# One phase for the MoE outputs, the gate logits and the first delta pieces

### What is the reference?

```python
# end of the first MoE: two routed rows per token plus the shared experts, norm, residual
x = x + layernorm(w1 * y_slots[slot1] + w2 * y_slots[slot2] + y_shared)
# front of the second mixer
xn = layernorm(x)
q, k, v = (silu(causal_conv4(xn @ W)) for W in (Wq, Wk, Wv))
alpha, beta = sigmoid(xn @ Wa + ba), sigmoid(xn @ Wb + bb)
# then, step by step along the 512 tokens of a batch
err = S @ k - v
S   = alpha * S - beta * outer(err, k)
o   = S @ q
```

### What was edited?

`phase_moe_out` and `phase_gates` become one phase, in which the twelve pieces of delta's round 0 are made too. The loop over batches is written out. The buffers of gathered rows, shared rows and x are doubled, so that loads run up to two batches ahead; the gathers read the slot numbers in place. The two scaling passes of the norms go from VectorE to ScalarE. A batch's gate logits are made as soon as its XT is there. Three pieces go with each batch after the first batch's XT, on three PSUM banks; a piece's root stands ahead of the norms on ScalarE, and its taps fill places between the norm steps on VectorE. `phase_delta` takes over weights, taps, heads and XT (four of its buffers now lie in XT), starts at round 0 with no clearing of four full buffers ahead of it, and builds its masks during round 0. The semaphores are retired ahead of the new phase and behind it.

```diff
+class DeltaInput:
+
+    def __init__(self, pr, stack):
+        sb = lambda n, s: pr.sb(stack, "c_" + n, s)
+        self.w = {m: sb("w_" + m, [P, KD, HG * DH]) for m in "gkqv"}
+        self.conv_t = [sb(f"conv_t{i}", [P, 3, HG, TAPS + 1]) for i in range(2)]
+        self.heads = {m: sb(f"{m}T0", [P, HG, SEQ]) for m in "kq"}
+        self.heads["v"] = sb("vT", [P, HG, SEQ])
...
+def phase_moe_out(pr, con, XT, rt, tab, first):
 
     nc, io = pr.nc, pr.io
+    T1 = TAPS - 1
+    UNITS = 3 * HG
+    PJ = 3
...
+        shared = [sb(f"shared{i}", [P, TPB, DM]) for i in range(2)]
+        picked = [[sb(f"picked{i}{k}", [P, TPB, DM]) for k in range(2)] for i in range(2)]
...
+        turned = [pr.ps(st, f"o_ps_tp{i}", [P, KD, P]) for i in range(2)]
+        z_ps = pr.ps(st, "o_ps_z", [P, NT, 2 * NH])
...
+        pj = [pr.ps(st, f"o_ps_pj{i}", [P, SEQ]) for i in range(PJ)]
...
+            def load(b):
+                e.dma_start(shared[b % 2][:, :, :], rows(io["y_shared"], b)).then_inc(shared_loaded[b % 2], 16)
+                e.dma_start(x[b % 2][:, :, :], rows(io["x1"], b)).then_inc(x_loaded[b % 2], 16)
+            load(0)
...
+            e.dma_start(first.w["k"][:, :, :], io["w_k"][0]).then_inc(w_loaded["k"], 16)
+            load(1)
+            for m in "qv":
+                e.dma_start(first.w[m][:, :, :], io["w_" + m][0]).then_inc(w_loaded[m], 16)
+            for b in range(NB):
+                e.wait_ge(x_new, TPB * (b + 1))
+                e.dma_start(rows(io["x2"], b), x[b % 2][:, :, :]).then_inc(x_stored, 16)
+                e.wait_ge(xt_done, TPB * (b + 1))
+                e.dma_start(io["xt_d"][b], XT[:, b, :, :]).then_inc(xt_stored, 16)
+                if b + 2 < NB:
+                    e.wait_ge(y_done, TPB * (b + 1))
+                    e.wait_ge(x_stored, 16 * (b + 1))
+                    load(b + 2)
...
+            for b in range(NB):
+                if b >= 2:
+                    e.wait_ge(y_done, TPB * (b - 1))
+                for c in range(TPB):
                     for k in range(2):
...
+                        n = b * TPB + c
+                        e.indirect_dma_start(picked[b % 2][k][:, c, :], None, io["y_slots"].rearrange("t p d -> (t p) d"),
+                                             bass.IndirectOffsetOnAxis(rt.slot[:, k, n:n + 1], 0)).then_inc(picked_loaded[b % 2][c], 16)
...
+            def turn(b):
+                for c in range(TPB):
+                    j = b * TPB + c
+                    e.wait_ge(x_normed, j + 1)
+                    if j >= 2:
+                        e.wait_ge(xt_done, j - 1)
+                    for k in range(KD):
+                        mm = e.transpose(turned[c % 2][:, k, :], xn[:, c, k * P:(k + 1) * P], con["ident"][:, :])
+                    mm.then_inc(turn_ready, 1)
...
+            def unit(u):
...
+                if u >= PJ:
+                    e.wait_ge(conv_step, T1 * (u - PJ + 1))
+                for k in range(KD):
+                    mm = e.matmul(pj[u % PJ][:, :], first.w[m][:, k, h * DH:(h + 1) * DH], XT[:, 0, k, :],
+                                  start=(k == 0), stop=(k == KD - 1))
+                mm.then_inc(pj_ready, 1)
+            for b in range(NB):
+                if b > 0:
+                    unit(3 * b)
+                if b == NB - 1:
+                    unit(3 * b + 1)
+                turn(b)
+                if b == 0:
+                    unit(0)
+                if b < NB - 1:
+                    unit(3 * b + 1)
+                    unit(3 * b + 2)
+                gate_logits(b)
+            unit(UNITS - 1)
+            e.wait_ge(logs_done, NG)
...
+            def scale(b, src, dst, mv_ready, mv, ln, rs, nb, ln_done, rstd, offset, normed):
+                e.wait_ge(mv_ready, TPB * (b + 1))
+                e.activation(ln[:, :], mv[:, :, 1], ACT.Ln, bias=con["eps"][:, :]).then_inc(ln_done, 1)
+                e.wait_ge(ln_done, b + 1)
+                e.activation(rs[:, :], ln[:, :], ACT.Exp, scale=-0.5).then_inc(rstd, 1)
+                e.wait_ge(rstd, b + 1)
+                e.wait_ge(offset, b + 1)
+                for c in range(TPB):
+                    e.activation(dst[:, c, :], src[:, c, :], ACT.Identity, bias=nb[:, c:c + 1], scale=rs[:, c:c + 1]).then_inc(normed, 1)
...
+            def tap(u):
...
+                e.wait_ge(pj_ready, u + 1)
+                e.activation(dest(u), pj[u % PJ][:, :], ACT.Identity, bias=first.conv_t[0][:, m, h, TAPS:TAPS + 1],
+                             scale=first.conv_t[0][:, m, h, TAPS - 1:TAPS]).then_inc(tap_done, 1)
+            def silu(u):
+                e.wait_ge(conv_step, T1 * (u + 1))
+                e.activation(dest(u), dest(u), ACT.Silu).then_inc(silu_done, 1)
...
+            scale_y(0)
+            scale_x(0)
+            take_turned(0)
+            for b in range(1, NB):
+                if b > 1:
+                    tap(3 * b - 3)
+                scale_y(b)
+                tap(3 * b - 3 if b == 1 else 3 * b - 2)
+                scale_x(b)
+                if b == 1:
+                    tap(1)
+                tap(3 * b - 1)
+                if b == NB - 1:
+                    tap(UNITS - 3)
+                take_turned(b)
+            tap(UNITS - 2)
+            e.preload_act_table_set("silu_and_others")
+            for u in range(2 * HG - 1):
+                silu(u)
...
+            e.preload_act_table_set("silu_and_others")
+            for u in range(2 * HG - 1, UNITS):
+                silu(u)
...
+            def sums(b):
+                i = b % 2
...
+                for c in range(TPB):
+                    e.wait_ge(picked_loaded[i][c], 32 * (b // 2 + 1))
+                    e.scalar_tensor_tensor(y[:, c, :], picked[i][0][:, c, :], weight(0, c), shared[i][:, c, :], ALU.mult, ALU.add).then_inc(half_sum, 1)
+                    e.wait_ge(half_sum, TPB * b + c + 1)
+                    e.scalar_tensor_tensor(y[:, c, :], picked[i][1][:, c, :], weight(1, c), y[:, c, :], ALU.mult, ALU.add).then_inc(y_done, 1)
+                means(b, y, lambda c: e.wait_ge(y_done, TPB * b + c + 1), y_stats, y_st, y_means, y_mv)
+            def residual(b):
+                offset(b, y_mv, y_rs, y_nb, y_rstd, y_offset)
+                e.wait_ge(x_loaded[b % 2], 16 * (b // 2 + 1))
+                for c in range(TPB):
+                    e.wait_ge(y_normed, TPB * b + c + 1)
+                    e.tensor_tensor(x[b % 2][:, c, :], x[b % 2][:, c, :], yn[:, c, :], ALU.add).then_inc(x_new, 1)
+                means(b, x[b % 2], lambda c: e.wait_ge(x_new, TPB * b + c + 1), x_stats, x_st, x_means, x_mv)
+            def taps(u):
...
+                for s in range(1, TAPS):
+                    if s > 1:
+                        e.wait_ge(conv_step, T1 * u + s - 1)
+                    o = dest(u)[:, s:SEQ]
+                    e.scalar_tensor_tensor(o, pj[u % PJ][:, 0:SEQ - s], first.conv_t[0][:, m, h, TAPS - 1 - s:TAPS - s], o,
+                                           ALU.mult, ALU.add).then_inc(conv_step, 1)
+            x_shift = lambda b: offset(b, x_mv, x_rs, x_nb, x_rstd, x_offset)
+            sums(0)
+            residual(0)
+            x_shift(0)
+            for b in range(1, NB):
+                sums(b)
+                if b == 1:
+                    e.wait_ge(taps_loaded, 16)
+                else:
+                    taps(3 * b - 3)
+                residual(b)
+                taps(3 * b - 3 if b == 1 else 3 * b - 2)
+                x_shift(b)
+                if b == 1:
+                    taps(1)
+                taps(3 * b - 1)
+            taps(UNITS - 3)
+            taps(UNITS - 2)
...
+            e.wait_ge(z_ready, NB)
             e.tensor_tensor(z[:, :, :], z_ps[:, :, :], bias[:, :].unsqueeze(1).to_broadcast([P, NT, 2 * NH]), ALU.add).then_inc(z_done, 1)
             e.wait_ge(z_done, 1)
             e.wait_ge(soft_step, 3)
...
+            taps(UNITS - 1)
...
+def phase_delta(pr, con, XT, tab, given):
...
-        w = {m: sb("w_" + m, [P, KD, HC]) for m in "gkqv"}
-        conv_t = [sb(f"conv_t{i}", [P, 3, HG, TAPS + 1]) for i in range(2)]
+        w, conv_t = given.w, given.conv_t
+        in_XT = [XT[:, b, :, :].rearrange("p c (h m) -> p c h m", h=HG) for b in range(NB)]
         ln_w, ln_b = sb("ln_w", [P, DH]), sb("ln_b", [P, DH])
         xs = [sb(f"xs{i}", [P, KD, SEQ]) for i in range(2)]
-        heads = [{m: sb(f"{m}T{i}", [P, HG, SEQ]) for m in "kq"} for i in range(2)]
-        values = sb("vT", [P, HG, SEQ])
-        for pair in heads:
-            pair["v"] = values
+        heads = [given.heads, {m: sb(f"{m}T1", [P, HG, SEQ]) for m in "kq"}]
+        heads[1]["v"] = given.heads["v"]
...
-        A = sb("A", [P, TPB, HG, P])
+        A, Z, negv, o = in_XT
...
             load_round(1)
+            load_w("g", 0)
+            e.dma_start(xs[0][:, :, :], io["xt_d"][0]).then_inc(xs_loaded[0], 16)
+            e.sem_inc(ct_loaded[0], 16)
+            for m in "kqv":
```

(190 more changed lines are left out.)

102 lines of the change are left out of this document (43 added, 59 removed).

### Where does the old version spend its time?

How to read it: one execution, slowest core, us unless ns; L and a number is a source line. 1 busy time by engine, 2 the same in 40 slices (tenths; PEclk the granted TensorE clock), 3 DMA queues, 4 the chain that set the end, 5 groups by cost and what they waited for, 6 DMA issues and landing times. The chain is left out here.

```text
span 3529.6 us, 42686 instructions
## 1 busy us (share of the span) xinstructions
PE 3032.6 (86%) x13268; PEld 1735.9 (49%) x13269; DVE 1875.7 (53%) x4458; ACT 1177.9 (33%) x2104; POOL 655.0 (19%) x813
## 2 busy tenths in 40 slices
PE   7899879989993289999999999999999986599276
PEld 3344354446662246556656556666556655244122
DVE  5676720001113437777767777677777765045532
ACT  3555300112221123544444544444454443021121
POOL 1111012001113210321222322222221222200000
PEclk9999969989996579999999999999999997799588
DMA  3001150022224410011000110001100000632101
GB/s 108 24 12 36 63 203 12 24 107 65 65 65 151 153 74 13 18 44 49 13 25 25 43 43 25 13 25 49 43 19 25 13 13 13 241 110 78 42 36 48
DMA packets 66770, 196.86 MB, mean 56 GB/s; under 512 B 10512, under 2 KB 11168, under 8 KB 60192
## 3 DMA queue, kind: packets, MB, share of 16 engines
q1 hardware_dynamic: 43392, 133.67, 10.2%
q0 software_dynamic: 12256, 39.89, 3.5%
q10 hardware_dynamic: 10944, 21.02, 1.6%
HBM read 137.90 MB, written 56.66 MB: 55 GB/s over the span
## 5 line engine op out<-in xcount | busy, mean ns | idle before, releaser
L1923 DVE SCALAR_TENSOR_TENSOR c_conv<-c_ps_pj,c_conv_t,c_conv 128x511 f32<-128x511 f32 x528 | 393.9, 746 | 48.9 <-ACT c_conv L1770 36.5
L1559 PE MATMUL c_ps_pj<-c_xs,c_w_v 128*128 128x512 f32 x512 | 258.2, 632 | 0.0
L2134 PE MATMUL d_ps_yo<-d_w_o,d_heads 128*128 128x512 f32 x512 | 225.8, 604 | 24.0 <-DMA d_heads<-ot_d 24.0
L1559 PE MATMUL c_ps_pj<-c_xs,c_w_k 128*128 128x512 f32 x512 | 232.7, 598 | 11.0 <-DMA c_xs<-xt_d 11.0
L1572 PE MATMUL c_ps_pj<-c_w_g,c_xs 128*128 128x512 f32 x512 | 227.6, 592 | 0.0
L1559 PE MATMUL c_ps_pj<-c_xs,c_w_q 128*128 128x512 f32 x384 | 175.6, 601 | 26.3 <-DVE c_conv L1923 24.9
L1770 ACT ACTIVATE c_conv<-c_ps_pj,c_conv_t 128x512 f32<-128x512 f32 x176 | 136.4, 775 | 147.8 <-PE c_ps_pj L1559 144.4
L2134 PEld LDWEIGHTS d_ps_yo<-d_w_o,d_heads 128*128 128x128 f32 x512 | 99.1, 194 | 149.1 <-issue 149.1
L1944 DVE TENSOR_TENSOR c_block_X<-c_block_X,c_block_t 128x126 f32<-128x126 f32 (+22 forms) x496 | 140.1, 282 | 17.1
L1572 PEld LDWEIGHTS c_ps_pj<-c_w_g,c_xs 128*128 128x128 f32 x512 | 94.9, 190 | 107.6 <-issue 107.6
L1559 PEld LDWEIGHTS c_ps_pj<-c_xs,c_w_k 128*128 128x128 f32 x512 | 93.4, 192 | 106.9 <-issue 93.9
(11 more groups left out here) (363 smaller groups left out, 6030.9 us busy)
## 6 DMA issues: line engine op xcount, KB each, us to landing
c_xs<-xt_d SPq DMA_DIRECT2D x16, 1024.0 KB, 4.9
ot_d<-c_oT ACTq DMA_DIRECT2D x64, 256.0 KB, 2.0
d_heads<-ot_d POOLq DMA_DIRECT2D x16, 1024.0 KB, 7.3
b_w_gu<-in_w_gu SPq DMA_DIRECT2D x8, 1408.0 KB, 23.4
y_slots<-x_y SPq DMA_DIRECT2D x40, 256.0 KB, 2.0
a_x<-in_x SPq DMA_DIRECT2D x8, 1024.0 KB, 6.4
x_w_dn<-in_w_dn SPq DMA_DIRECT2D x8, 768.0 KB, 10.7
x<-a_x SPq DMA_DIRECT2D x4, 1024.0 KB, 4.3
```

The lines of the kernel that those rows point to most:

```text
L1559: mm = e.matmul(bank_of[u][:, :], w["kqv"[u // HG]][:, k, (u % HG) * DH:(u % HG + 1) * DH], xs[xb][:, k, :], start=(k == 0), stop=(k == KD ...
L1923: e.scalar_tensor_tensor(oc, bank_of[u][:, 0:SEQ - s], conv_t[buf][:, m, h, TAPS - 1 - s:TAPS - s], oc, ALU.mult, ALU.add).then_inc(conv_s ...
L2134: mm = e.matmul(yo[c % 2][:, :], heads[:, c, h, :], w_o[:, h, :], start=(h == 0), stop=(h == NH - 1))
```

### How long did it take before?

| | before |
|---|---|
| median of 3 runs | 3530.2 us (3527.02 to 3532.83) |
| the profiled execution's own time | 3531.2 us |
| its span in the trace | 3529.6 us |
| PE busy in the span | 3032.6 us (86%) |
| DVE busy | 1875.7 us (53%) |
| ACT busy | 1177.9 us (33%) |
| POOL busy | 655.0 us (19%) |

### What did the forecast say?

VectorE's stream was to bound the stretch: four batches 100 us, later first sum 4, last pieces and tables 25, phase ends and entry 10, so 139 instead of 218, 79 less, rounds unchanged: 3451 us, range 3432 to 3476.

### Did it help?

Run time went down by 2.5%.

The changed kernel takes 3439.3 us (median of 4 runs, 3437.9 to 3440.0) beside 3528.6 us for the kernel before on the same chip: a ratio of 0.9746 with an interval of 0.9729 to 0.9763, 89.3 us less.

The account below looks back on a forecast made before the run.

Parts of the forecast that it names:

- VectorE sets the length of a batch: MoE output batches: VectorE's stream sets the end, about 25 us a batch instead of 26.6, 100 us for four.
- some 8 us a batch of such waits: VectorE's waits in a batch: 6 us for the last gather plus 2 in shorter waits; doubled buffers remove most.
- Scaling passes to ScalarE: Norms of the batches: two scaling passes leave VectorE, the first 8.2 us over four batches, together 4 us a batch.
- 3 us of waits on: VectorE in each batch: estimated 3 us added for waits on ScalarE between the pieces' taps.
- Last pieces and gate tables: Work standing behind the four batches, estimated at 25 us.
- the first sum: Start of the batches on VectorE: some 4 us later, since loads of two batches share the DMA.
- Phase end and entry: Between the batches' work and round 0: two more ends of phases and round 0's entry, estimated at 10 us.
- The way to end slower: TensorE stays at its lower clock: 25 of the 79 us lost; 3540 us only with further stalls; slower had 0.02.

### Why was the prediction right?

The forecast was 3451 us, 79 less, from a stretch of 139 us (first sum of the MoE outputs to VectorE's first step of round 0) in place of 218. Measured are 3439.3 us, 89.3 less, and a stretch of 125.7 us.

**Main cause.** The gain has two parts, and one run splits them. With the gate logits and the twelve pieces put behind the batches, and all else as in the change, the kernel took 3477.1 us, 52.0 less than the kernel before. These 52 us need no logits or pieces beside the batches; by the traces they are stages that became shorter: the batches 104.5 to 75.4 us, the way from the last batch to the finished logits 46.2 to 32.9, and from there to round 0 67.5 to 57.0. In the first of these the waits for gathers behind the first wait fell from 29.6 to 4.5 us. In the second the kernel before had TensorE wait 12.9 us over the end of a phase and a load, and in the third 11.0 us for x at the start of delta, while GpSimd cleared four full buffers:

```profile
1225.79 27.52 PE L1245 MATMUL g_z_ps<-g_w_ab,XT 128*128 128x32 f32 x128 [12.92 <-DMA g_bias<-in_b_ab]
```

```profile
1272.94 16.80 PE L1559 MATMUL c_ps_pj<-c_xs,c_w_k 128*128 128x512 f32 x32 [11.02 <-DMA c_xs<-xt_d]
```

Those rows name the causes within the 52 us; they were not undone one by one. The other 37.8 us come from where the logits and the pieces stand, and not all of that is overlap. Put into one block, the logits took 27.4 us at a granted clock of 0.50; the change leaves 5.5 us of them behind the last turned rows. By an estimate from these rows some 22 of the 37.8 us are the logits, about 13 of these the lower clock (four groups at 3.65 us would take 14.6), and the other 16 or so are pieces that run while VectorE and ScalarE do the norms of the batches.

**VectorE sets the length of a batch: right.** About 25 us a batch were forecast, 100 for four; it was 98.8 us, from the first sum to the end of the ninth piece's taps. The four were not equal: the first, without taps, took 21.6 us, the others 26.3, 25.5 and 25.5. With the pieces alone put behind the gate tables a batch took 16.6 us where no transfer was late, 8.9 less: the 6.9 us of taps and the 3.7 us of wait on a root go, and two waits of 0.66 us on ScalarE, which taps had filled, come back.

**Why the waits for gathers go: the forecast named the wrong part.** It took some 8 us a batch of such waits off and put this down to the doubled buffers. The 8 us did go, but with the buffers kept and the run-ahead taken away the kernel took 3442.0 us, only 2.7 more, and behind the first batch VectorE waited for no gather, where it had waited 23.9 us before. So this term came out right by another part of the change. It is not the longer batch either: with the pieces put behind the tables and the run-ahead taken away as well, VectorE waited only 1.4 us for gathers behind the first batch, though from a batch's last sum to the fourth sum of the next, which needs the last gathers, there are some 15 us of work in that kernel as in the kernel before (an estimate, waits left out). What is left by the rows is the issue: GpSimd no longer issues the shared rows (0.8 us), and the gathers read the slot numbers in place, so that it issues a batch's eight in 10 us (1093.7 to 1103.8 us) where it took 15.8 with the copies (1115.6 to 1131.4 us). That is argued from rows and not tried alone.

**Scaling passes to ScalarE, 4 us a batch off and 3 us of waits on:** these two terms leave 1 us a batch, and in the stretch it came to nothing. With the passes back on VectorE it was 126.3 us instead of 125.7. That kernel as a whole took 3451.7 us, 12.4 more; in its trace 10.5 us of this lie behind the stretch, in unchanged code, and why stays open.

**The mis-sized terms.** Last pieces and gate tables were set at 25 us and took 17.4 (from the end of the ninth piece's taps to ScalarE's last silu at 1218.4 us); the first sum was to come 4 us later and came, counted from the end of the experts, 1.3 later. Phase end and entry were set at 10 us and took 9.5. Counted like the forecast, with the later first sum, the stretch is 127.0 us; of the 12.0 us to 139, 7.6 are the last pieces and tables and 2.7 the first sum. Neither term was read from a row. Of the 92.5 us by which the stretch shrank, 4.1 were lost at once: the first two chunks of round 0 stand 10.6 us apart instead of 6.5, since TensorE there waits 1.9 us for x and then takes 5.4 us for a piece at a granted clock of 0.68, where a piece at 1.00 takes 3.6. What lies behind the stretch varies by more than that, 2206.7 to 2220.5 us in the traces of the eight kernels.

**The way to end slower, TensorE at its lower clock throughout:** not seen in the change, where the clock was 0.62 to 1.00 in 20 us windows of the batches. But it goes with the order of the work: with the pieces alone put behind the tables the clock was 0.50 in the batches, and 32 logit matmuls took 7.0 us there, where right behind pieces they take 3.65 to 3.87. With the logits alone put behind the batches the clock in the batches stayed up, at 0.76 to 0.91, but the 128 logit matmuls in one block took 24.8 us, 101 of them in a window at 0.53, and the kernel 3461.4 us, 22.1 more.

### What carries over to other kernels?

Ahead of a merge of phases, cut the stretch into stages and ask of each how much is wait, how much is another engine's work, and how much goes with the phase's end: here more than half of the gain, 52.0 of 89.3 us, was there without logits or pieces beside the batches. Overlap into a busy engine's chain is worth the work's serial time less what it adds to that chain: the twelve pieces took 41 us alone and came back as some 9 us in each of three batches, so that their overlap is worth about 16 us by the estimate above, not 41. Where a transfer already fits into the work between two uses, running ahead into a second buffer adds little (2.7 us here); ask first how long its issue takes.

### What did the hardware show?

A block of matmuls can hold TensorE busy without a pause and yet run at the lower of its two levels, 1.2 GHz. Windows of the block of logits, in the kernel before and in the one with logits and pieces behind the batches:

```profile
1226.00:1253.00 27.00, 27.00 (x128) 27.00 (x128) 0.00 (x0) 0.00 (x0) 0.00 (x0) 0.50 0.00 1
```

```profile
1184.00:1211.00 27.00, 27.00 (x129) 27.00 (x128) 0.00 (x0) 0.80 (x2) 0.00 (x0) 0.50 0.10 39
```

The engine is busy in all 27.00 us of both and the granted clock is 0.50. In the batches ahead of both TensorE had only turned rows in short bursts, and in the kernel before it then stood idle for 12.9 us. Right behind pieces the same matmuls ran at 0.92 to 1.00, 32 of them in 3.65 to 3.87 us.

The DMA engines moved 402 GB/s at a busy share of 1.02 between 1120 and 1140 us of the changed kernel, when rows of the next batches and weights were loading and the first batch was being stored. The Trainium skill, DMA: Bandwidth & Descriptors, section Where 436 GB/s comes from, puts the ceiling of the 16 ports at 435 GB/s and calls a measured 425 near it; the trace agrees, with 402 under both. The same section has the HBM side bind at about 358 GB/s for transfers between HBM and SBUF; in this kernel on one core the trace does not agree, since 402 is above that.

A switch of ScalarE's function tables took 1.3 us here. The Trainium skill, ScalarE: Activation LUTs, section What ACT_TABLE_LOAD costs, gives 1283 ns for the load and 2.66 us for the switch with its drain. This trace agrees on the first and not on the second: in the tail of the phase the load is 1.28 us, and the first silu starts 1.30 us after the load does, with the activation ahead of it over by then.

```profile
1201.66 0.78 ACT L1296 ACTIVATE c_vT<-o_ps_pj,c_conv_t 128x512 f32<-128x512 f32 x1
1202.46 1.28 ACT L1320 ACT_TABLE_LOAD   x1
1203.76 2.19 ACT L1301 ACTIVATE c_kT<-c_kT 128x512 f32<-128x512 f32 x4
```
